# The causal mask of the maximum pass, from a TensorE matmul into VectorE's maximum, in the third attention of an eight-stage kernel

## The edit

For layer 3's attention alone, the mask matmul of the maximum pass is left out, and the score matmuls start their bank anew. In place of one reduction to three maxima, VectorE issues two operations a head that add the mask (from SBUF, bf16) to the scores in PSUM, write the masked scores back over them, and accumulate the maximum: one over 128 columns, one over 256. Two maxima come out, so the combining operation goes. A semaphore increment (`dl`) stands ahead of each pair. The mask of the second pass stays, and so does the first layer's attention, which has no mask.

```diff
-        mx = sb("mx", [P, NH, 3])
+        mx = sb("mx", [P, NH, T])
...
-                                         start=not causal, stop=True, skip_group_check=causal)
+                                         start=True, stop=True)
...
                             if not first or k >= 2:
                                 pe.wait_ge(a["mx"], (i + 1) * NH + (k - 1))
-                            if causal:
-                                score_mask(2 + k % 2, "mask_q")
...
                     def maximum(u, hh):
                         dve.wait_ge(a["s"], u * NH + (hh + 1))
-                        keys = L if l == L1_ATTN else P
-                        dve.tensor_reduce(mx[:, hh, 0:nm],
-                                          PS[:, 2 + hh % 2, 0:nm * keys].rearrange("p (t k) -> p t k", t=nm),
-                                          AX.X, ALU.max).then_inc(a["mx"], 1)
+                        b = 2 + hh % 2
+                        if l == L1_ATTN:
+                            dve.tensor_reduce(mx[:, hh, 0:T], PS[:, b, 0:2 * L].rearrange("p (t k) -> p t k", t=T),
+                                              AX.X, ALU.max).then_inc(a["mx"], 1)
+                        else:
+                            dve.sem_inc(a["dl"], 1)
+                            for t, cols in ((0, slice(0, P)), (1, slice(P, 384))):
+                                ins = dve.tensor_tensor_reduce(PS[:, b, cols], PS[:, b, cols], w("cbf", "mask_q")[:, cols], 1.0,
+                                                               -3e38, ALU.add, ALU.max, mx[:, hh, t:t + 1])
+                            ins.then_inc(a["mx"], 1)
...
                     def maximum_parts(k, par):
                         hs = slice(k * NH // 2, (k + 1) * NH // 2)
                         dve.drain()
-                        if nm == 3:
-                            dve.tensor_tensor(mx[:, hs, 1], mx[:, hs, 1], mx[:, hs, 2], ALU.max)
-                            dve.drain()
```

More of the change, by code:

```diff
@@ L225, in block_program @@
               for l, own in ((L1_ATTN, "ld ks qs kq va pl s mx mtr mev"), (L2_ATTN, "split eva evd pn pg"),
-                             (L3_ATTN, "ld ks qs kq va pl s mx mtr mev lat lats"))}
+                             (L3_ATTN, "dl ld ks qs kq va pl s mx mtr mev lat lats"))}
         FF = {l: {n: sem(f"f{l}_{n}") for n in ("gate ge gx g y o oc " + own).split()}
@@ L1606, in _ @@
                     ntr, nk, half = COPIES[l], KEY_HEADS[l], NH // 4
-                    nm = 2 if l == L1_ATTN else 3
                     result = acc if l == L1_ATTN else Y
```

## What the kernel has to compute

```python
latent = x @ Wc_down
q = (latent @ Wq_up).reshape(Bsz, Tlen, N_HEAD, HEAD_DIM)
kv = latent @ Wkv_up
k, v = (kv[..., :HEAD_DIM], kv[..., HEAD_DIM:])
att = jnp.einsum('bthd,bsd->bhts', q, k) * scale
att = jnp.where(causal[None, None], att, -jnp.inf)
att = jax.nn.softmax(att, axis=-1)
y = jnp.einsum('bhts,bsd->bthd', att, v).reshape(Bsz, Tlen, C)
return y @ Wc_proj
```

## Baseline

| what | value |
|---|---|
| time, median of 3 runs | 1881.12 us (1879.36 to 1881.54) |
| the profiled execution's own time | 1879.98 us |
| its span | 1878.1 us |
| TensorE matmul busy | 1303.5 us (69%) |
| VectorE busy | 1278.6 us (68%) |
| ScalarE busy | 775.8 us (41%) |
| GpSimd busy | 420.3 us (22%) |
| TensorE's granted clock, mean | 0.828 of full speed |

### Profiler output for the unedited kernel

The page is one execution under the profiler, slowest core; times in us unless marked ns, Lnnn a source line. Parts: engine busy times, 40 slices in busy tenths (PEclk is TensorE's granted clock), DMA queues, the critical chain, the costliest instruction groups (busy, mean ns, idle before and its releaser), DMA issues.

```text
span 1878.1 us, 28508 instructions
## 1 busy us (share of the span) xinstructions
PE 1303.5 (69%) x8838; PEld 900.0 (48%) x8838; DVE 1278.6 (68%) x3333; ACT 775.8 (41%) x1332; POOL 420.3 (22%) x628
## 2 busy tenths in 40 slices
PE   2665657999767776557766665466666699976776
PEld 2544545888633333443333332355555444445665
DVE  5989987666666674556666565777877466647776
ACT  3343352333336665534444443233333156643333
POOL 3335342000133230112222222222221122200000
PEclk8887888999859888866777777687877699988998
DMA  6000000000000000000000000000000000000000
GB/s 254 0 0 0 0 0 1 0 0 0 0 1 1 0 1 1 0 1 1 0 0 0 0 0 1 1 1 0 0 0 0 0 2 1 1 1 1 0 0 22
DMA packets 5657, 13.66 MB, mean 7 GB/s; under 512 B 225, under 2 KB 4449, under 8 KB 5089
## 3 DMA queue, kind: packets, MB, share of 16 engines
q1 hardware_dynamic: 5600, 12.96, 1.8%
HBM read 11.91 MB, written 1.05 MB: 7 GB/s over the span
## 4 chain that ended last, share of the span: by engine, by line
issue 59%; PE 10%; DVE 9%; POOL 7%; POOLq 6%; DVEq 4%; ACT 3%; ACTq 2%
DVEq L1563 3%; DVE sbuf L1562 2%; POOL w_l0f L431 2%; POOLq L430 2%; PE PS L901 2%; PE PS L976 1%; POOLq L356 1%; PE PS L924 1%; POOL trs L357 1%; PE PS L918 1%; POOL PT L324 1%; PE PS L882 1%; POOL hrs L357 1%; POOL PT L317 1%; ACTq L535 1%
## 5 line engine op out<-in xcount | busy, mean ns | idle before, releaser
L1641 DVE TENSOR_REDUCE mx<-PS 128x2 f32<-128x512 f32 (+1 forms) x256 | 156.0, 620 | 83.5 <-PE PS L924 74.9
L602 ACT ACTIVATE w_l0f<-PS 128x512 f32<-128x512 f32 (+1 forms) x256 | 136.7, 543 | 104.7 <-PE PS L931 102.5
L355 POOL TENSOR_TENSOR tve<-tmv,eps 128x2 f32<-128x2 f32 x64 | 12.5, 195 | 741.2 <-DVE tmv L1427 739.0
L755 ACT ACTIVATE sg<-PS 128x512 f32<-128x512 f32 (+1 forms) x104 | 60.3, 580 | 202.3 <-PE PS L1338 202.0
L1144 PE MATMUL PS<-w_l0f,VA 128*32 128x256 f32 (+1 forms) x1024 | 88.5, 523 | 62.7 <-POOL w_l0f L431 48.4
L667 ACT ACTIVATE w_l0f<-PS,one_c 128x384 f32<-128x384 f32 x128 | 75.4, 589 | 134.1 <-PE PS L1132 133.4
L1338 PE MATMUL PS<-hT,w_l0f 128*128 128x256 f32 x512 | 122.4, 385 | 0.0
L850 PE MATMUL PS<-cb,w_const 128*128 128x256 f32 x128 | 43.8, 474 | 99.5 <-DVE sbuf L1567 99.4
L2074 DVE TENSOR_TENSOR y<-sg,PS 128x512 f32<-128x512 f32 (+1 forms) x104 | 69.2, 666 | 59.8 <-ACT sg L755 47.2
L1338 PEld LDWEIGHTS PS<-hT,w_l0f 128*128 128x128 f32 x512 | 94.9, 194 | 11.0
L1773 DVE SCALAR_TENSOR_TENSOR w_l0f<-w_l0f 128x384 f32<-128x384 f32 x128 | 77.6, 615 | 31.9 <-ACT w_l0f L667 27.1
(11 more groups left out here) (362 smaller groups left out, 3509.4 us busy)
## 6 DMA issues: line engine op xcount, KB each, us to landing
w_l0f<-in_l0f SPq DMA_DIRECT2D x1, 3076.0 KB, 13.8
w_l2f<-in_l2f SPq DMA_DIRECT2D x1, 2214.0 KB, 19.8
w_l3f<-in_l3f SPq DMA_DIRECT2D x1, 1736.0 KB, 23.4
w_l0a<-in_l0a SPq DMA_DIRECT2D x1, 1093.0 KB, 7.5
result<-X SPq DMA_DIRECT2D x1, 896.0 KB, 4.6
X<-in_x SPq DMA_DIRECT2D x1, 768.0 KB, 9.7
w_l1f<-in_l1f SPq DMA_DIRECT2D x1, 582.0 KB, 15.5
PT<-in_cbf SPq DMA_DIRECT2D x1, 576.0 KB, 10.6
```

The source lines that it names most:

```text
L602: act.activation(P8[:, hh % 8, 0:width], PS[:, hh % 2, 0:width], ACT.Exp, scale=SM_SCALE).then_inc(a["pt"], 1)
L1641: dve.tensor_reduce(mx[:, hh, 0:nm], PS[:, 2 + hh % 2, 0:nm * keys].rearrange("p (t k) -> p t k", t=nm), AX.X, ALU.max).then_inc(a["mx"], 1)
```

## A guess before measuring

TensorE was taken to set the pace in layer 3's attention, with a thin lead over VectorE. A 1.05 us gain against a 1.5 us loss gave about 0.5 us an image, 4 us for eight: 1885 us, range 1867 to 1902 us.

## On the chip

New time over old: 1.0065, so slower.

| kernel | median, us | lowest to highest | runs | profiled execution's own time, span |
|---|---|---|---|---|
| before | 1880.24 | 1877.40 to 1881.54 | 4 | 1879.98, 1878.1 |
| changed | 1893.09 | 1890.02 to 1894.17 | 4 | 1890.02, 1888.2 |

The changed kernel is slower: its ratio to the kernel before is 1.0065, with a 95% interval from 1.0052 to 1.0078, which is 12 us of 1880. Between the two profiles, the stage's last residual addition moves from 1687.41 us to 1696.15 us, 8.7 us of the 10.1 us between the spans; the first of the eight images' maxima begin at 1488 us in both.

A forecast was written before the change was run, and what follows sets the result against it.

The forecast's parts named there:

- the slow side: Layer 3's attention, VectorE: a dearer masked pair of 0.95 us a head would make the kernel about 1900 us.
- TensorE sets the pace with a thin lead: Layer 3's attention: TensorE busy 20.37 us of a 22.55 us image, VectorE 15.11 us; two banks alone separate them.
- The mask matmul at 0.15 us a head: Layer 3's maximum pass: removing one mask matmul a head saves TensorE about 0.15 us, 2.4 us an image.
- VectorE's pair at 0.8 us, 0.25 us above the reduction: Layer 3's maxima: two masked operations replace a 0.553 us reduction, adding 4.0 us an image before the saved combining operations.
- The net of +0.5 us an image, 4 us in all,: Layer 3's attention: loss where VectorE works without a wait, less gain where it waited; 4 us over eight images.
- Both terms of the net: Per image: 1.05 us gained in about seven heads where VectorE waited, 1.5 us lost in about seven where it did not.
- The strongest way to the other side: VectorE's 0.29 us slack a head swallows the extra 0.16 us; most of 2.4 us an image comes through, about 1866 us.

## Review

### Why the direction came out and the size did not

The prediction forecast a small loss, 1885 us, by weighing TensorE's relief against VectorE's dearer pair. The kernel came out slower at 1893.09 us, inside the range of 1867 to 1902 us, but three times as far above the kernel before as forecast. That it lies inside is in part luck: the slow side was reasoned from a dearer operation pair (0.95 us a head, about 1900 us), and the pair came out cheaper than its 0.8 us. The 1900 us does not follow from the sum either, which charges the pair in about seven heads an image: 0.15 us more in each, over eight images, is 8.4 us and gives 1893 us, the measured time by accident.

**The main cause is TensorE's granted clock.** Over the 140 us in which the stage runs steadily it was 1.00 in the kernel before and 0.90 in the changed one, and about two thirds of the loss is due to that: the changed kernel took 0.65% more than the kernel before, and with nine unneeded matmuls an image placed in TensorE's waits, so that the clock came back to 0.98, it took 0.22% more. The difference of 0.43% or 8 us (the two ratios' intervals are 1.0052 to 1.0078 and 1.0013 to 1.0031) leaves out what the clock still took in the two images in which it fell there. What brings the clock down is the work taken from TensorE. With the mask matmul taken out alone, VectorE's reduction kept, the clock was 0.93 and the time all but unchanged (0.9987 of before, 1879.36 us); with VectorE's masked pair alone, the matmul put back as work that nothing needs, the clock was 1.00 and the kernel took 1887.07 us, less than the changed kernel. In the image whose trace was followed, the chain is: VectorE works through a burst (normalisation, splitting of the maxima) in which its maxima come late; TensorE, with one matmul a head less to do, waits 0.61, 0.24, 0.34 and 0.85 us within 5 us, where it waited 0.44 and 0.50 us before; its clock goes to half; behind that sixteen value matmuls take 1.51 us where they took 0.86 us. The Trainium skill, "TensorE: Matmul & The Clock Gate", section "A second HAM failure mode: psum-queue depth-cycling", tells of a kernel that cycles through PSUM banks and in which short idle times between groups of matmuls make the clock swing between its two states; this trace agrees, with the clock at 0.67 of full in the stretch behind waits of which none exceeds 0.85 us.

**That TensorE sets the pace with a thin lead** (the prediction's first step) was borne out, the thinness above all: with the matmul out alone and the clock held by the unneeded matmuls, one of the eight images fell from 22.54 to 21.72 us, and with VectorE's pair alone it rose to 23.25 us at full clock.

**The mask matmul at 0.15 us a head** was sized well: two heads start 0.53 us apart in the changed kernel, and 0.70 us apart before. Of its 2.4 us an image, the prediction let 1.05 us through to the time. With the matmul out alone and the clock held 0.82 us came through, 0.40% of the time. Without holding the clock, 0.13% was left of it (0.01 to 0.24%).

**VectorE's pair at 0.8 us, 0.25 us above the reduction**, was sized too high: back to back a head takes 0.60 us, the reduction 0.51 us, and VectorE's busy time of an image rose from 15.1 to 17.4 us and not to the 18.6 us of the forecast. The reads of the accumulator, 0.141 us each, hide beside the next operation. The Trainium skill, "VectorE: DVE Perf Modes", section "Two Vector instructions with no wait between them", says that an operation that writes out its accumulator is two instructions; the trace shows as many accumulator reads as masked operations. A single pair by itself, though, ends about 0.74 us after its start, where the reduction took 0.55 us, so its bank is free about 0.19 us later.

**The net of +0.5 us an image, 4 us in all,** is near what the changed kernel costs with the clock nearly held, 0.22% or 4.1 us in all, but in part by chance: at full clock its images took 22.82 and 22.85 us against 22.54 us, 0.3 us more each, and the two images in which the clock still fell took 23.74 us. Both terms of the net were somewhat too large, 1.05 us where 0.82 us was measured and 1.5 us where 1.1 us was (22.83 less 21.72 us), so their errors partly cancelled.

**The step that failed** is the one behind the whole sum: matmul durations were taken from rows at full clock, as if they would stay there when TensorE has less to do and waits more. The kernel before ran this stretch at 1.00, the changed kernel at 0.90, and the prediction has no term for that; it was worth about 8 of the 12 us. The strongest way to the other side (1866 us, VectorE's slack taking up the dearer pair and most of the 2.4 us an image coming through) did not come about: even without VectorE's part, the relief reached 1871.88 us only with the clock held by unneeded work, and 1879.36 us without.

What stays open is why the clock fell in some images and not in others of the same kernel: with the mask matmul taken out alone, waits of 0.66, 0.71 and 0.40 us stood ahead of a fall in one image, and waits of 0.74, 0.76 and 0.32 us in the same heads of the next left the clock at 1.00. Open too is what part of VectorE's cost lies in its time and what part in the later release of the bank.

### What to carry to other kernels

When work is taken from TensorE in a stretch that runs at full clock with short waits, ask what the clock will do with the wider waits, and read the granted clock by short stretches, not by the mean of the run (0.828 before, 0.822 after). Two halves of a change that moves work between engines are worth running alone: here each half alone beat the two together. And price an operation with an accumulator by the distance of starts, and by its end where another engine waits for it, not by the sum of its busy times.

### What the runs showed of the hardware that was not expected

More work made the kernel faster, three times: nine unneeded matmuls an image took 0.43% off the changed kernel's ratio and 0.27% off that of the kernel with only the mask matmul taken out, and the sixteen mask matmuls an image, put back into the changed kernel where nothing needed them, took 0.37% off. A fall of the clock needed no long pause: waits of 0.24 to 0.85 us, 2.04 us in all, came ahead of it in the changed kernel, while waits of 0.94 us in the same heads of the kernel before left it at 1.00. Nor did their sum decide it: with only the mask matmul taken out, the clock fell behind 1.77 us of such waits in one image and stayed at 1.00 behind 1.82 us in the next. Among the images shown, one in which the clock fell cost between 1.1 us (23.93 us against 22.82 us) and 3.5 us (25.23 us against 21.71 us) more than one at full clock in a kernel with the same needed work.
